# Four GNN layers on one core: in the pair pass ScalarE fetches one tile in 64 by one-row transfers

## What was changed

In the pair pass, and there alone, 23 tiles (127, 191, ... 1535) are left out of GpSimd's gathers. ScalarE reads their row numbers into registers and issues 128 transfers of one row each, 16 rows in each of two places of a half, over four halves to a tile, 79 tiles ahead of the tile's own number at the start. The rows go to four places of their own in SBUF (`pair_place`), each with a semaphore; SyncE waits for it before it counts the group. The table of offsets by which VectorE finds an item's row now reaches to these places; three steps, an addition and a load of the row numbers in the setup make it so. The parts of the diff that are left out here join semaphores of other stages into fewer, with the waits' values moved accordingly.

```diff
@@ -12,6 +12,8 @@
 LEAD = 2
 SIDE_FIRST, SIDE_EVERY = 8, 6
 SIDE_LOAD = 32
+PAIR_FIRST, PAIR_EVERY, PAIR_AHEAD = 127, 64, 79
+PAIR_PLACES = 4
 Z_RGROUPS = 4
 Z_LEAD = 2
 BLOCK = 8
@@ -81,6 +83,12 @@
     SIDE_SPAN = SIDE_EVERY * GT * P
     SIDE_BASE = (SIDE_FIRST + 1) * GT * P - SIDE_SPAN
     assert SIDE_FIRST == RGROUPS and RGROUPS - SIDE_EVERY == LEAD and SIDE_BASE + len(SIDE) * SIDE_SPAN <= E
+    PAIR = list(range(PAIR_FIRST, NT - GT, PAIR_EVERY))
+    PAIR_HALVES = PAIR_EVERY // HALF
+    NPAIR = -(-len(PAIR) // PAIR_PLACES) * PAIR_PLACES
+    assert PAIR_FIRST % GT == GT - 1 and PAIR_EVERY % HALF == 0 and PAIR_FIRST + PAIR_EVERY * NPAIR > NT and len(PAIR) <= 32
+    assert PAIR_AHEAD <= PAIR_FIRST - (PAIR_HALVES - 1) * HALF
+    assert PAIR_AHEAD + (PAIR_HALVES - 1) * HALF + HALF - 1 + NW <= PAIR_PLACES * PAIR_EVERY + HALF
     CHUNKS = NW // CW
     assert CHUNKS * CW == NW and NI % P == 0 and TILES >= TROWS >= NT
     IG = NI // P
@@ -160,6 +168,9 @@
         ew_parts = big[:, STAT_AT:STAT_AT + NPARTS * NI // 2].bitcast(bf16).rearrange("p (n a) -> p n a", a=NPARTS)
         SMALL_AT = RB + OB + WB + 224
         assert ONE_AT + BODY * P <= SMALL_AT and STAT_AT + NPARTS * NI // 2 <= SMALL_AT + 11 * (NW + 1)
+        PAIR_AT = RB + OB + WB
+        pair_place = big[:, PAIR_AT:PAIR_AT + PAIR_PLACES * ACW].rearrange("p (u f) -> p u f", f=ACW)
+        assert PAIR_AT + PAIR_PLACES * ACW <= SMALL_AT + 3 * (NW + 1)
         work = work_flat[:, 0:4 * CC].rearrange("p (a c) -> p a c", a=4)
         dl_tab = sb("dl_tab", [P, NTAB])
         ew_tab = sb("ew_tab", [P, NTAB])
@@ -184,8 +195,9 @@
         w_z = sb("w_z", [P, 2, SCW])
         b1c = sb("b1c", [P, HM])
         score_tab = ew_tab[:, 0:NI]
-        side_tab = sb("side_numbers", [64 + len(SIDE), P], i32)
+        side_tab = sb("side_numbers", [96 + len(PAIR), P], i32)
         side_of = [side_tab[64 * k:64 * k + len(SIDE), :] for k in range(2)]
+        pair_of = side_tab[96:96 + len(PAIR), :]
         rows_all = sb("rows", [13, max(7 * SCW, NI // 2, PLAN_HALVES * PLAN_WORDS)])
         rows = rows_all[0:1, 0:7 * SCW].rearrange("o (a f) -> o a f", f=SCW)
 
@@ -330,6 +342,11 @@
         deg = small[:, 11, 0:NW]
         deg_r = small[:, 12, 0:NW]
         no_dst = work[0:BODY, 0, 2 * F:3 * F]
+        pair_at = work_flat[:, 4 * CC:]
+        pair_hit = pair_at[:, 0:IG * NPAIR].rearrange("p (g k) -> p g k", k=NPAIR)
+        pair_tile, pair_move = (pair_at[:, IG * NPAIR + k * NPAIR:IG * NPAIR + (k + 1) * NPAIR] for k in range(2))
+        pair_slot = pair_at[:, IG * NPAIR + 2 * NPAIR:IG * NPAIR + 2 * NPAIR + IG]
+        assert PAIR_EVERY % SLOTS == 0 and IG * NPAIR + 2 * NPAIR + IG <= WB - 4 * CC
         found = ring_flat[:, 0:2 * CC].rearrange("p (b k f) -> p b k f", b=2, f=F)
         found_i = found.bitcast(i32)
         lower = work[:, 2:4, :].rearrange("p b (k f) -> p b k f", f=F)
@@ -444,9 +461,20 @@
 
             return no < PASSES - 1 and g in SIDE
 
+        s_pair = [sem(f"pair_rows{k}") for k in range(PAIR_PLACES)]
+
+        def pair_tile_of(no, g):
+
+            t = g * GT + GT - 1
+            return PAIR.index(t) if no == PASSES - 1 and t in PAIR else None
+
+        def left_out(no, g):
+
+            return has_side(no, g) or pair_tile_of(no, g) is not None
+
         def landed_count(no, g):
 
-            return 16 * sum(tiles_of(k) - has_side(n, k) for n in range(no + 1)
+            return 16 * sum(tiles_of(k) - left_out(n, k) for n in range(no + 1)
                             for k in range(g % RGROUPS, g + 1 if n == no else TGROUPS, RGROUPS))
 
         def gather_tiles(pool, no, tab, slots, groups, width):
@@ -455,7 +483,7 @@
             for g in range(TGROUPS):
                 if g >= groups:
                     pool.wait_ge(s_free, freed + g - groups + 1)
-                for k in range(tiles_of(g) - has_side(no, g)):
+                for k in range(tiles_of(g) - left_out(no, g)):
                     t = g * GT + k
                     pool.indirect_dma_start(
                         out=slots[:, t % (groups * GT), 0:width], out_offset=None, in_=tab,
@@ -469,6 +497,10 @@
                 if has_side(no, g):
                     sp.wait_ge(s_side, 16 * P)
                     sp.sem_clear(s_side)
+                k = pair_tile_of(no, g)
+                if k is not None:
+                    sp.wait_ge(s_pair[k % PAIR_PLACES], 16 * P)
+                    sp.sem_clear(s_pair[k % PAIR_PLACES])
                 sp.sem_inc(s_landed[no], 1)
 
             for g in range(lead):
@@ -504,6 +536,29 @@
                                                guaranteed_mod_val=0, out_of_modulus=row_bytes) for word in words)
                     at = numbers[e % SIDE_LOAD] // size
                     sp.dma_start(slots[e:e + 1, t % RSLOTS, 0:width], flat[:, bass.ds(at, width)]).then_inc(s_side, 16)
+
+            return fetch
+
+        def pair_rows(no, tab, width, row_bytes):
+
+            flat, size = tab.rearrange("n f -> (n f)").unsqueeze(0), row_bytes // width
+
+            numbers = []
+            first = (PAIR_FIRST - PAIR_AHEAD) // HALF - (PAIR_HALVES - 1)
+
+            def fetch(act, q, part):
+                k, j = (q - first) // PAIR_HALVES, 2 * ((q - first) % PAIR_HALVES) + part
+                if not 0 <= k < len(PAIR):
+                    return
+                for e in range(j * P // (2 * PAIR_HALVES), (j + 1) * P // (2 * PAIR_HALVES)):
+                    if e % SIDE_LOAD == 0:
+                        numbers.clear()
+                        words = [nc.alloc_registers(f"pair{no}_{k}_{e + i}", engines=[act.engine]) for i in range(SIDE_LOAD)]
+                        nc.regs_load(words, pair_of[k:k + 1, e:e + SIDE_LOAD])
+                        numbers.extend(nc.snap(word, engines=[act.engine], donate=True, min_val=0, max_val=(N - 1) * row_bytes,
+                                               guaranteed_mod_val=0, out_of_modulus=row_bytes) for word in words)
+                    at = numbers[e % SIDE_LOAD] // size
+                    act.dma_start(pair_place[e:e + 1, k % PAIR_PLACES, :], flat[:, bass.ds(at, width)]).then_inc(s_pair[k % PAIR_PLACES], 16)
 
             return fetch
 
@@ -793,6 +848,9 @@
                 nc.gpsimd.iota(node_id[:], [[P, NW + 1]], base=0, channel_multiplier=1, **kw)
                 nc.gpsimd.iota(item_id[:, 0:IG], [[P, IG]], base=0, channel_multiplier=1, **kw)
                 nc.gpsimd.iota(tile_last, [[GT * P, RG]], base=GT - 1, channel_multiplier=GT, **kw)
+                nc.gpsimd.iota(pair_tile, [[PAIR_EVERY, NPAIR]], base=PAIR_FIRST, channel_multiplier=0, **kw)
+                for k in range(PAIR_PLACES):
+                    nc.gpsimd.memset(pair_move[:, k::PAIR_PLACES], float(PAIR_AT + (k - PAIR_FIRST % SLOTS) * ACW))
                 nc.gpsimd.iota(wplus1[:, 0:NW], [[1, NW]], base=1, channel_multiplier=0, **kw).then_inc(s_const, 1)
                 nc.gpsimd.memset(acc[:, NW, 0:F], 0.0)
                 nc.gpsimd.memset(acc[:, :, F:F + 1], 1.0)
@@ -840,6 +898,9 @@
                 side_src = src[SIDE_BASE:SIDE_BASE + len(SIDE) * SIDE_SPAN].rearrange("(k s) -> k s", s=SIDE_SPAN)[:, SIDE_SPAN - P:]
                 for to in side_of:
                     sp.dma_start(to, side_src).then_inc(s_last, 16)
+                span = PAIR_EVERY * P
+                pair_src = src[PAIR_FIRST * P - span + P:][0:len(PAIR) * span].rearrange("(k s) -> k s", s=span)[:, span - P:]
+                sp.dma_start(pair_of, pair_src).then_inc(s_last, 16)
                 sp.wait_ge(s_pad, 4)
                 full = (NT - 1) * P
                 for rows_of, a, pad, s_copied in ((dst_rows, dst, pads.bitcast(i32)[:, P:2 * P], s_rows),
...
@@ -976,7 +1037,8 @@
                 nc.vector.memset(tile_cnt[:, NW:NW + 1], float(E // P))
                 dve.wait_ge(s_const, 1)
                 nc.vector.tensor_scalar(is_node[:], node_id[:, 0:NW], float(N), None, ALU.is_lt)
-                dve.wait_ge(s_last, 64)
+                dve.wait_ge(s_last, 80)
+                nc.vector.tensor_scalar(pair_of, pair_of, 4 * ACW, None, ALU.mult)
                 nc.vector.tensor_scalar(side_of[0], side_of[0], 2 * NPARTS * F, None, ALU.mult)
                 step = Steps(dve, s_dve, 0, 4)
                 step(nc.vector.tensor_scalar(side_of[1], side_of[1], 4 * F, None, ALU.mult))
@@ -995,7 +1057,7 @@
                 step.end()
 
                 dve.wait_ge(s_starts, 1)
-                step = Steps(dve, s_dve, 4, 10)
+                step = Steps(dve, s_dve, 4, 13)
                 step(nc.vector.tensor_tensor(bound[:, 0:NW], bank[5][:, 0:NW], wplus1[:, 0:NW], ALU.add))
 
                 step(nc.vector.tensor_tensor(le, bound[:, 0:NW].unsqueeze(1).to_broadcast([P, IG, NW]),
@@ -1028,6 +1090,11 @@
                 nc.vector.tensor_scalar(field_at, item_slot, float(BANK_BYTES), float(PSUM_AT), ALU.mult, ALU.add)
```

(42 more changed lines are left out.)

## The program it belongs to

```
h = relu(layernorm(x))
# layers 0, 1, 2: neighbours' rows, summed (or weighted and summed) at dst
out[dst] += table[src] * weight
# layer 3
hihj = concat([h[src], h[dst]], axis=-1)
exp_e = exp(silu(bn(hihj @ Wf + bf)))          # bn: batch statistics over all edges
we = weight[src] * exp_e
a = we / segment_sum(we, dst)[dst]
z = silu(bn(einsum('ed,hdk->ehk', hihj, Wg) + bg))
out = bn(segment_sum(a * z, dst)) + x
```

## Baseline

| | |
|---|---|
| median of three runs | 11,161.95 us |
| the profiled execution, its own time / its span | 11,161.24 / 11,159.4 us |
| GpSimd busy | 8,105.4 us (73%) |
| TensorE busy (matmul) | 4,263.1 us (38%), granted clock 0.599 on average |
| VectorE busy | 3,426.9 us (31%) |
| ScalarE busy | 3,212.5 us (29%) |
| gathers of the pair pass, L460, x1563 | 1,505.0 us busy, 494.3 us idle before them, of it 476.0 us "issue" |
| store of `z` of a half, 1 MB, from issue to landing | 5.4 us |
| ScalarE's two copies of scores, done after the start of the store's issue | 0.9 us |

### Its profile

How to read it: one execution, slowest core, us unless ns; L and a number is a source line. 1 busy time by engine, 2 the same in 40 slices (tenths; PEclk the granted TensorE clock), 3 DMA queues, 4 the chain that set the end, 5 groups by cost and what they waited for, 6 DMA issues and landing times. The chain is left out here.

```text
span 11159.4 us, 116195 instructions
## 1 busy us (share of the span) xinstructions
PE 4263.1 (38%) x19462; PEld 2991.6 (27%) x19463; DVE 3426.9 (31%) x7386; ACT 3212.5 (29%) x7261; POOL 8105.4 (73%) x8241
## 2 busy tenths in 40 slices
PE   1222223342222233333333433333453334433687
PEld 0111111121111112111111333333353333333576
DVE  4000001110001112000001422222245677777898
ACT  3333333343333334333333300000031111111465
POOL 4777777657777775777777677777767777777676
PEclk5555555665555555555555556566675555555899
DMA  3333333233333333333333222222215555555443
GB/s 104 81 81 81 81 81 81 77 88 81 81 81 81 81 81 102 81 81 81 81 81 81 59 54 54 54 54 54 54 49 151 155 161 162 166 166 169 149 168 133
DMA packets 702697, 1070.02 MB, mean 96 GB/s; under 512 B 164743, under 2 KB 547068, under 8 KB 675212
## 3 DMA queue, kind: packets, MB, share of 16 engines
q0 software_dynamic: 323616, 664.87, 23.2%
q10 hardware_dynamic: 247712, 225.10, 6.2%
q1 hardware_dynamic: 130793, 174.77, 4.9%
HBM read 904.67 MB, written 161.05 MB: 95 GB/s over the span
## 5 line engine op out<-in xcount | busy, mean ns | idle before, releaser
L460 POOL DMA_INDIRECT big<-table_parts,tile_cols x4596 | 4347.7, 946 | 1563.6 <-issue 1400.2
L645 PE MATMUL psum<-big 128*128 x4992 | 1727.3, 505 | 3993.7 <-SPq L472 3340.1
L645 PEld LDWEIGHTS psum<-big 128*128 128x128 bf16 x4992 | 665.2, 140 | 4795.5 <-issue 2615.8
L460 POOL DMA_INDIRECT big<-ptable,tile_cols x1563 | 1505.0, 963 | 494.3 <-issue 476.0
L460 POOL DMA_INDIRECT big<-table,tile_cols x1532 | 1453.0, 948 | 469.5 <-issue 467.0
L602 ACT ACTIVATE big<-big,ones 128x2048 bf16<-128x2048 bf16 x312 | 624.4, 2001 | 3573.5 <-PE psum L645 2381.5
L595 ACT ACTIVATE big<-iota_col,dl_tab 128x128 bf16<-128x128 f32 x4992 | 1490.6, 387 | 33.3 <-PEq L772 12.8
L1663 PE MATMUL psum<-acc,big 128*128 x3328 | 782.0, 418 | 1216.7 <-DVE big L1640 1204.7
L624 DVE TENSOR_REDUCE acc<-psum 128x128 f32<-128x384 f32 (+1 forms) x196 | 109.7, 560 | 3559.2 <-PE psum L649 1783.1
L718 PE MATMUL psum<-big 128*128 x3328 | 746.6, 416 | 1164.0 <-SPq L472 640.2
L1663 PEld LDWEIGHTS psum<-acc,big 128*128 128x128 f32 x3328 | 700.6, 315 | 1297.9 <-issue 1297.7
(11 more groups left out here) (302 smaller groups left out, 4268.4 us busy)
## 6 DMA issues: line engine op xcount, KB each, us to landing
big<-table_parts SPq DMA_DIRECT2D x11904, 0.8 KB
big<-dl_rows ACTq DMA_DIRECT2D x104, 1024.0 KB
zrows<-big ACTq DMA_DIRECT2D x104, 1024.0 KB, 5.4
big<-zrows SPq DMA_DIRECT2D x104, 1024.0 KB, 4.9
big<-table_parts,tile_cols POOLq DMA_INDIRECT x4596
big<-table SPq DMA_DIRECT2D x3968, 0.5 KB
table_parts<-big SPq DMA_DIRECT2D x42, 672.0 KB, 3.5
big<-ptable,tile_cols POOLq DMA_INDIRECT x1563
```

Source lines behind the costliest of these rows:

```text
L460: pool.indirect_dma_start(out=slots[:, t % (groups * GT), 0:width], out_offset=None, in_=tab, in_offset=bass.IndirectOffsetOnAxis(ap=idx_t ...
L645: last = nc.tensor.matmul(held, m, rows_t, start=False, stop=False, skip_group_check=True)
```

## On the chip

The kernel needs nearly the same time, 0.25% less.

The changed kernel takes 11,134.57 us (median of 17 runs, 11,125.77 to 11,140.67), against 11,161.95 us for the kernel before on the same chip (17 runs). The ratio is 0.9975, with a 95% interval of 0.9968 to 0.9983: 27.4 us, or 0.25%, faster.

The account below looks back on a forecast made before the run. The prediction took GpSimd's chain of gathers to bound the pair pass. From 11,162 us it took 29 us for 23 gathers and added 2.5 us for setup, giving 11,135.5 us; it predicted 11,136 us, range 11,127 to 11,162.

Parts of the forecast that it names:

- 29.1 us forecast for the 23 gathers: GpSimd's chain in the pair pass: 23 of 1,563 gathers fewer, at 1.265 us each, take 29.1 us off.
- 2.5 us had been put down for the setup: Setup: three dependent VectorE steps on 13 x 24 numbers and an addition add an estimated 2 to 3 us.
- ScalarE's work would stay off the path: Pair pass: ScalarE has room for 32 rows in a half, 16.9 us of work against about 18.8 us.
- The step that gives ScalarE's price: ScalarE in the pair pass: a row costs 0.43 us, as on SyncE, so 32 rows need 13.8 us a half.
- 16.9 us was forecast for a half: ScalarE's half: 0.9 + 6.9 + 1.9 + 6.9 + 0.3 us for store and copies, rows, square, rows, load's issue.
- the first 16 rows fit just before the square: ScalarE's half: the first 16 rows, 6.9 us, fit before the square at 7.7 us, the other 16 after it.
- 8.9 us later rather than 7: ScalarE's load of the next places: issued about 7 us later than before, some 6 us ahead of its first comparison.
- absorbed, as forecast: VectorE in the pair pass: its 2.9 us of waiting in each half absorb a small slip of the load of places.
- The way to a slower kernel: Pair pass: a row costs ScalarE 0.55 us, a half takes 20.7 us, about 11,310 us in all; slower had chance 0.15.

## Afterwards

### Why the prediction was right, and where it had a term wrong

The main cause is what was forecast: in the pair pass GpSimd issues gather after gather and waits for nothing else (in the changed kernel once, for 1.0 us), and 23 of 1,563 gathers fewer shorten its chain by 23 times its step. With the same row transfers on ScalarE, the pass took 1,975.0 us with all 1,563 gathers and 1,946.0 us with 1,540; the difference of 29.0 us stands against 29.1 us forecast for the 23 gathers. With all gathers put back and ScalarE's transfers kept, the kernel took 11,164.7 us against 11,169.8 us for the kernel before, a difference within its uncertainty.

The time forecast was 11,136 us and the time measured 11,134.6 us. That it came so near is partly luck, for three things that the forecast did not have right offset each other. The pass became 34.1 us shorter and not 29.1 us, because gathers that last longer than the others had become fewer: with all gathers kept and the rows fetched as well, the pass was already 5.1 us shorter than before. Against that, 4.8 us were lost ahead of the pass, and 2.5 us had been put down for the setup where nothing shows. The span of the profiled executions fell by 30.5 us, the median time by 27.4 us.

That ScalarE's work would stay off the path was right too. With the 23 gathers left out and no row fetched at all, the kernel was 27.9 us faster than the kernel before, and with the rows fetched 27.4 us faster; and with the rows fetched GpSimd waited for a free place for only 1.0 us in the whole pass. The Trainium skill, SBUF — State Buffer, section "Who interferes with whom", says that only a DMA issued by GpSimd can be held up by VectorE. The new transfers are issued by ScalarE, and no run here measures that by itself.

The step that gives ScalarE's price was wrong in its parts and nearly right in its sum. The prediction took 0.43 us for a row from a stretch of SyncE's transfers, in which SyncE also did other work. On ScalarE a row costs 0.49 us: 5.34 us for 16 transfers, little more than SyncE's 5.14 us, but 5.0 us for reading 32 numbers, where SyncE takes 2.1 us. For 32 rows that is 15.7 us rather than 13.8 us. The prediction also counted the 1.92 us of ScalarE's squaring of a half in full, though the trace shows the next transfers issued 0.07 us after the square starts. The two errors offset each other: 16.9 us was forecast for a half and 17.0 us is the average in the trace, in halves with rows that last 19.0 us (18.8 us over all halves, as forecast).

The prediction had the first 16 rows fit just before the square. They do not. In the halves of the timelines the square used to start 7.7 us after the issue of the half's store and now starts 11.2 us after it, and the load of places leaves 16.7 us after the store instead of 7.8 us, 8.9 us later rather than 7. It is late in 40 halves and costs VectorE 91.3 us of waiting over the pass. This was absorbed, as forecast, since VectorE had 319.4 us of waiting for landed rows, of which 175.5 us are left.

The 2 to 3 us for the setup were too many. The new steps there are 1.62 us of VectorE (0.482, 0.484, 0.480 and 0.172 us), and the first gather of the first pass started at 266.9 us, against 268.2 us before. They do not show in the path.

The way to a slower kernel was real, and close. The prediction's rival was a row that costs ScalarE 0.55 us, with a time of 11,310 us; the price is 0.49 us. With 40 transfers in a half instead of 32, the same bytes and 2.9 us more of ScalarE's work, the kernel took 11,244.1 us, 74.3 us more than the kernel before: VectorE waited 315.6 us for loads of places and GpSimd 126.0 us for free places in the ring.

### What to carry to other kernels

Where one engine issues gather after gather without waiting, each gather taken from it is worth its step, until another engine fills up; take the step from start to start, 1.25 to 1.27 us here, and not from the busy time of 0.96 us. Before moving issues to an engine that also feeds the pass, add up what its sequencer does in one period, with the price measured on that engine, and see what its delayed instructions feed: 17.0 us of 19.0 us was free of charge here, and 2.9 us more cost 102 us against the change. Compute that runs beside the issues is not added to them: here 16 transfers went out while a square of 1.92 us ran.

### What the runs showed of the hardware

The same kind of instruction took a different time on two sequencers. Reading 32 row numbers into registers, on SyncE in the kernel after and then on ScalarE, and last the one-row transfers of ScalarE (ns min/median/max):

```profile
L534 SPq TENSOR_LOAD <-side_numbers x496: 1864/2128/2351, 299.6 to 8167.7; - x166
```

```profile
L557 ACTq TENSOR_LOAD <-side_numbers x92: 3309/5016/5992, 8417.7 to 10149.9; - x92
```

```profile
L561 ACTq DMA_DIRECT2D big<-ptable x2944: 227/234/1451, 8422.8 to 10166.6; - x197
```

The transfer itself is alike on both, 0.234 us here and 0.225 us in the median on SyncE; the reading is 5.0 us against 2.1 us. Why it is so stays open.

A gather takes 0.94 us or, now and then, up to 1.28 us. Such a one from the timeline of the kernel before:

```profile
9303.64 0.48 DVE L1603 TENSOR_SCALAR big<-big,iota_row 128x512 f32<-128x512 f32 x1
9303.74 1.20 POOL L460 DMA_INDIRECT big<-ptable,tile_cols  x1 [0.30 <-issue]
```

From 8,900 to 9,900 us, each of the 77 gathers over 1.0 us in the kernel before overlaps one of VectorE's compares of 128x512, while only 175 of the 714 others do. What decides in most cases is when the compare starts. Over the whole pass, 146 compares started 0.1 to 0.3 us ahead of a gather, and 144 of these gathers took over 1.0 us. Each was longer by the time from 0.11 to 0.13 us after its own start to the end of the compare: above, the compare ends 0.38 us after the gather's start, and the gather is 0.26 us longer. The other way round, the 58 compares that started 0.5 to 0.7 us after a gather's start took 0.56 us in the median, where a compare takes 0.48 us.

The Trainium skill, SBUF — State Buffer, section "Who interferes with whom", says that VectorE in a mode that uses two ports holds a port pair which it shares with GpSimd, and that the later of the two waits. The trace agrees in that whichever starts its part first makes the other wait, a gather until the compare's end; whether the compares run in such a mode no row shows. In the changed kernel 3 of the 142 gathers over 1.0 us of the pass have no compare beside them but one of VectorE's additions of 128x128.

This is where the 5.1 us lie. "Above 0.944" is the sum of what the gathers took over their median; the step is what is left of the pass, for each gather. The changed kernel's one wait, 0.7 us beyond the usual 0.30 us between gathers, is taken off as well:

| kernel | gathers | pass, us | above 0.944, us | step, us | compares 0.1 to 0.3 us ahead of a gather, and gathers over 1.0 us behind them |
|---|---|---|---|---|---|
| before | 1,563 | 1,980.1 | 29.5 | 1.249 | 146, 144 |
| all gathers, rows fetched as well | 1,563 | 1,975.0 | 24.3 | 1.249 | 105, 104 |
| after | 1,540 | 1,946.0 | 23.2 | 1.249 | 97, 97 |
| 23 gathers left out, no rows | 1,540 | 1,949.3 | 27.5 | 1.249 | 138, 137 |
| 45 gathers left out, no rows | 1,518 | 1,923.5 | 29.2 | 1.249 | 138, 138 |

So 28.7 of the 34.1 us by which the pass became shorter are 23 steps of 1.249 us, and 6.3 us are gathers that are held up less, with 0.7 us for the one wait against them. Two runs with rows fetched have fewer compares just ahead of a gather than the three without. It fits that VectorE's compares shift in time when it waits for the places; that was argued from the traces only, and no run held the compares in place.

The 4.8 us given back ahead of the pair pass lie in the last projections of that stage. The same work before and then after (from and to in us, length, busy us of TensorE, its weight loads, VectorE, ScalarE and GpSimd, granted clock, DMA share, GB/s):

```profile
8377.00:8384.00 7.00, 4.72 (x28) 4.30 (x28) 1.96 (x9) 1.95 (x9) 0.00 (x0) 1.00 0.23 67
```

```profile
8375.00:8385.50 10.50, 8.58 (x28) 7.39 (x28) 1.47 (x7) 1.50 (x6) 0.00 (x0) 0.60 0.15 44
```

TensorE's granted clock was 1.00 before, the upper of its two levels (2.4 GHz), and 0.60 on average after, near the lower (1.2 GHz, 0.50); VectorE waited 8.9 us for the last block of projections and not 5.0 us. This stage took 144.5 us in the trace before and 149.3 us after. With the clock at 1.00 to the last projection it took 145.2 us in the changed kernel with every fourth row in two transfers; with the clock at 0.50 in the last 6 us of projections it took 149.6 and 149.5 us in the kernels without rows, and with 0.72 there it took 147.2 us with all gathers kept. So the loss goes with the moment at which the clock falls, and one kernel with the change had almost none of it; what sets that moment, and whether the change has a part in it, stays open.
